# Three score banks and one shared ring of two PSUM banks in an attention and experts kernel

**Profile.** How to read it: one execution, slowest core, us unless ns; L and a number is a source line. 1 busy time by engine, 2 the same in 40 slices (tenths; PEclk the granted TensorE clock), 3 DMA queues, 4 the chain that set the end, 5 groups by cost and what they waited for, 6 DMA issues and landing times.

```text
span 973.4 us, 18680 instructions
## 1 busy us (share of the span) xinstructions
PE 730.4 (75%) x5729; PEld 532.5 (55%) x5729; DVE 686.5 (71%) x1894; ACT 625.8 (64%) x1631; POOL 574.6 (59%) x787
## 2 busy tenths in 40 slices
PE   2578687777577688886896878887886799879580
PEld 1455454444344466665665656654665677678580
DVE  3487867776977578788886777888785887465551
ACT  3499868987598678776885777766785576220110
POOL 5457546645588665454876777636965478317413
PEclk8599999898899799998998999898997999789785
DMA  3812202100131225432443443432534355779851
GB/s 92 257 54 67 66 16 52 50 28 28 52 128 44 71 78 158 123 118 63 134 150 109 116 135 115 124 96 71 162 127 125 102 172 172 249 215 289 283 186 40
DMA packets 95447, 114.78 MB, mean 118 GB/s; under 512 B 11076, under 2 KB 62839, under 8 KB 95351
## 3 DMA queue, kind: packets, MB, share of 16 engines
q1 hardware_dynamic: 88086, 103.65, 34.7%
q0 software_dynamic: 4096, 8.40, 2.7%
q10 hardware_dynamic: 3168, 1.57, 0.5%
HBM read 89.39 MB, written 24.71 MB: 117 GB/s over the span
## 4 chain that ended last, share of the span: by engine, by line
PE 40%; DVE 19%; ACT 12%; issue 10%; POOL 9%; DMA 6%; SPq 3%; ACTq 0%; POOLq 0%; DVEq 0%; PEldq 0%
PE tbank L1135 8%; PE misc L1150 8%; ACT ering L824 6%; DVE modt L876 5%; PE sbank L1216 5%; PE moebank L1202 5%; PE moebank L1189 5%; ACT tring L745 4%; POOL ering L612 3%; DVE nmax L935 3%; PE misc L1163 2%; POOL w2f L685 2%; DVE w2f L955 2%; POOL slot_in L675 2%; DMA w2f<-slot_out,sidx 2%
## 5 line engine op out<-in xcount | busy, mean ns | idle before, releaser
L612 POOL TENSOR_TENSOR ering<-ering,rden 128x512 f32<-128x512 f32 (+3 forms) x512 | 355.4, 720 | 262.8 <-DVE rden L863 261.1
L935 DVE TENSOR_REDUCE nmax<-sbank 128x1 f32<-128x512 f32 (+3 forms) x512 | 236.7, 484 | 127.4 <-PE sbank L1218 123.7
L824 ACT ACTIVATE ering<-sbank,nmax 128x512 f32<-128x512 f32 (+3 forms) x512 | 267.2, 535 | 70.8 <-DVE nmax L935 69.2
L745 ACT ACTIVATE tring<-tbank,hb,hs 128x512 f32<-128x512 f32 (+1 forms) x384 | 271.7, 710 | 55.6 <-PE tbank L1135 51.0
L1135 PE MATMUL tbank<-ident,ering 128*128 128x128 f32 x1280 | 223.3, 292 | 48.7 <-DVE modt L876 38.3
L876 DVE SCALAR_TENSOR_TENSOR modt<-tring,ha,tbank 128x512 f32<-128x512 f32 (+1 forms) x384 | 247.5, 646 | 1.8 <-DMA slot_in<-modt 1.8
L1216 PE MATMUL sbank<-kstack,qstack 128*128 128x512 bf16 (+3 forms) x512 | 149.8, 319 | 109.6 <-ACT ering L824 90.2
L1135 PEld LDWEIGHTS tbank<-ident,ering 128*128 128x128 f32 x1280 | 147.8, 150 | 91.2 <-issue 37.4
L1216 PEld LDWEIGHTS sbank<-kstack,qstack 128*128 128x128 bf16 x512 | 52.0, 102 | 188.1 <-ACT ering L824 133.0
L824 ACT ACTIVATION_READ_ACCUMULATOR ering<-sbank,nmax 128x1 f32 x512 | 109.6, 214 | 0.0
L1218 PE MATMUL sbank<-causal,identb 128*128 128x128 bf16 x512 | 103.6, 229 | 0.0
(11 more groups left out here) (173 smaller groups left out, 825.1 us busy)
## 6 DMA issues: line engine op xcount, KB each, us to landing
wt<-w_folded SPq DMA_DIRECT2D x80, 320.0 KB, 3.5
wt<-L_ffn_W_pack SPq DMA_DIRECT2D x80, 258.0 KB, 2.8
qstack<-q_scratch SPq DMA_DIRECT2D x192, 32.0 KB
ering<-w_folded SPq DMA_DIRECT2D x19, 320.0 KB, 5.0
xg<-slot_in SPq DMA_DIRECT2D x21, 256.0 KB, 3.5
slot_out<-yb SPq DMA_DIRECT2D x21, 256.0 KB, 4.0
ering<-L_ffn_W_pack SPq DMA_DIRECT2D x19, 258.0 KB, 4.1
q_scratch<-qpart SPq DMA_DIRECT2D x24, 128.0 KB
```

The source lines that it names most:

```text
L612: g.tensor_tensor(e, e, rden[:, n % ERING, i:i + 1].to_broadcast([P, w]), ALU.mult).then_inc(s_prob, 1)
L745: a.activation(tring[:, m % TRING, 0:w], tbank[:, c, 0:w], ACT.Tanh, bias=hb[:, n % H:n % H + 1], scale=hs[:, n % H:n % H + 1]).then_inc(s ...
L824: a.activation(ering[:, n % ERING, P_OFF[q]:P_OFF[q] + w], sbank[:, (CHUNKS * n + Q_BANK[i]) % 2, Q_COL[i]:Q_COL[i] + w], ACT.Exp, bias=nm ...
L935: v.tensor_reduce(nmax[:, n % ERING, i:i + 1], sbank[:, (CHUNKS * n + Q_BANK[i]) % 2, Q_COL[i]:Q_COL[i] + w], AX.X, ALU.max, negate=True). ...
```

**Old kernel.**

| | before |
|---|---|
| median of 3 runs | 977.85 us (977.5 to 978.57) |
| the profiled execution: time / span | 976.04 us / 973.4 us |
| TensorE busy | 730.4 us, 75% of the span |
| VectorE busy | 686.5 us, 71% |
| ScalarE busy | 625.8 us, 64% |
| GpSimd busy | 574.6 us, 59% |
| mean granted TensorE clock | 0.907 |

**Task.**

```python
att   = softmax(where(causal, q @ k.T / sqrt(8), -inf))
fire  = sigmoid(softplus(steepness) * (att - 0.1 * abs(threshold)))
mod   = att * (fire + sigmoid(leak) * (1 - fire))
y     = (mod / (mod.sum(-1) + 1e-8)) @ v
x     = layernorm(x + y @ W_proj + b_proj)
h     = x @ W_in + b_in
route = top 2 of softmax(h @ W_gate + b_gate), normalised
moe   = sum_e route[e] * (relu(h @ W1[e] + b1[e]) @ W2[e] + b2[e])
out   = layernorm(x + moe @ W_out + b_out)
```

**Patch.** The scores get three banks, one for each of a head's three bank contents, and are written two steps ahead. `moebank` is gone: up, down, and the folding of weights take their banks from the ring `misc` of two banks, for which each use has a first step and a number of steps; a table gives each use the bank that has come free, and the use before it in that bank, whose reader TensorE waits for. Tiles, transposes of slots and foldings are moved to steps where a bank is free. In a step ScalarE does tanh and exp first and the copies out of `misc` after them. Late tiles' down products alternate between two transpose banks. The third unit's slots are scattered every 2 steps (3 before) and the second unit's tiles are spaced 5 steps (5.5 before).

```diff
-BANK_FREED_AT = [-1, 0, 0, 1]
+BANK_FREED_AT = [-3, -1, -1, 0]
+SBANKS, TBANKS, RBANKS = 3, 3, 2
-SCORES_LAG, T_LAG, TANH_LAG, STT_LAG = -1, 7, 8, 10
+SCORES_LAG, T_LAG, TANH_LAG, STT_LAG = -2, 7, 8, 10
-SCATTER_EVERY = [3, 3, 3, 2, 1]
+SCATTER_EVERY = [3, 3, 2, 2, 1]
-TILE_EVERY = [5.5, 5.5, 3, 2, 2]
+TILE_EVERY = [5.5, 5, 3, 2, 2]
+def place(step, name, which, back=False):
+    while step in TAKEN or max(BUSY[step], BUSY[step + 1]) >= RBANKS:
+        step += -1 if back else 1
+    TAKEN.add(step)
+    BUSY.update((step, step + 1))
+    USES.append((step, 2, name, which))
+    return step
...
+for e in range(E):
+    FOLD_AT.append(place(6 if not e else max(6 + 6 * e, FOLD2_AT[-1] + 1), "turn", e))
+    FOLD2_AT.append(place(FOLD_AT[-1] + 2, "fold", e))
...
-        ats.append(t0 if not j else ats[0] + int(TILE_EVERY[u] * j) if ats[-1] < LATE_AT else ats[-1] + 2)
+        at = t0 if not j else int(ats[0] + TILE_EVERY[u] * j) if ats[-1] < LATE_AT else ats[-1] + 2
+        if j and at < LATE_AT:
+            at = max(at, ats[-1] + 3, downs[-1] - 1)
+        if j % XG == 0:
+            XTS.append((place(at - 3, "xt", (u, j // XG), back=(at >= LATE_AT)), u, j // XG))
+            at = max(at, XTS[-1][0] + 2)
+        if at < LATE_AT:
+            at = place(at, "up", (u, j))
+            downs.append(place(at + 3, "down", (u, j)))
+        else:
+            downs.append(at + 4)
+        ats.append(at)
...
+    RELU_AT.append([at + 1 for at in ats])
+    KEEP_AT.append([at + 1 for at in downs])
...
+for at, steps, name, which in USES:
+    free = [n for n in range(RBANKS) if held[n][0] <= at]
+    n = max(free, key=lambda n: (-held[n][0], n))
+    BANK[name, which], PREVIOUS[name, which] = n, held[n][1]
+    held[n] = (at + steps, (name, which))
...
-        sbank = ps("sbank", [P, 2, 512])
-        tbank = ps("tbank", [P, CHUNKS, 512])
-        moebank = ps("moebank", [P, 512])
-        misc = ps("misc", [P, 2, 512])
+        sbank = ps("sbank", [P, SBANKS, 512])
+        tbank = ps("tbank", [P, TBANKS, 512])
+        misc = ps("misc", [P, RBANKS, 512])
...
+            # ScalarE, in a step: the copies of wiT and of the foldings, then
+                for c in range(CHUNKS):
+                    ...
+                        tanh(n, c)
+                for i in STEP_TILES[sub] if n < HEADS else []:
+                    ...
+                    a.activation(ering[...], sbank[:, Q_BANK[i], Q_COL[i]:Q_COL[i] + w], ACT.Exp, ...)
                 for gr in range(NG):
                     for b in at_batch(step, PV_AT[gr] + 4):
                         misc_copy(f"pv{gr}", b, yraw[:, :])
...
             def misc_free(name, which):
-                n = misc_use(name, which)
-                if n > 2:
-                    pe.wait_ge(misc_emptied[n % 2], misc_turn(name, which) - 1)
+                if PREVIOUS[name, which]:
+                    last, k = PREVIOUS[name, which]
+                    if last == "up":
+                        pe.wait_ge(s_mid, TILE0[k[0]] + k[1] + 1)
+                    elif last == "down":
+                        pe.wait_ge(s_keep, TILE0[k[0]] + k[1] + 1)
+                    ...
+                    else:
+                        pe.wait_ge(misc_emptied[misc_bank(last, k)], misc_turn(last, k))
...
             def up(u, j):
                 if n < LATE_TILE:
-                    if n:
-                        pe.wait_ge(s_keep, n)
+                    misc_free("up", (u, j))
...
             def down(u, j):
+                if n < LATE_TILE:
+                    misc_free("down", (u, j))
```

More of the change, by code:

```diff
@@ L3 @@
 from concourse import mybir
+import collections
 from contextlib import ExitStack
@@ L77 @@
 IDS_AT = [r + 8 for r in ROUTE_AT]
-SCATTER_EVERY = [3, 3, 3, 2, 1]
+SCATTER_EVERY = [3, 3, 2, 2, 1]
 SCATTER_AT = [[r + 9 + d * i for i in range(2 * n)] for r, d, n in zip(ROUTE_AT, SCATTER_EVERY, NU)]
-TILE_EVERY = [5.5, 5.5, 3, 2, 2]
 LATE_AT = STEPS * B + 12
-TILE_AT = []
+TILE_EVERY = [5.5, 5, 3, 2, 2]
+FOLD_AT, FOLD2_AT = [], []
+C2_AT = STEPS + 5
+USES = [(-9, 1, "vec", 0), (-8, 1, "xT", 0), (-7, 1, "q", 0), (-6, 1, "k", 0), (-5, 1, "v", 0),
+        (2, 1, "wiT", 0), (3, 2, "wgf", 0)]
+for b in range(B):
+    o = STEPS * b
+    if b:
+        USES += [(o + XT_AT, 2, "xT", b), (o + Q_AT, 2, "q", b), (o + K_AT, 2, "k", b), (o + V_AT, 2, "v", b)]
+    USES += [(o + at, 5, f"pv{g}", b) for g, at in enumerate(PV_AT)] + [(o + at, 2, f"yt{g}", b) for g, at in enumerate(YT_AT)]
+    USES += [(o + YOT_AT, 2, "yT", b), (o + PROJ_AT, 2, "proj", b), (o + T1T_AT, 2, "t1T", b), (o + H_AT, 2, "h", b),
+             (o + GATE_AT, 2, "gate", b)]
+USES += [(at, 2, "cnt", u) for u, at in enumerate(CNT_AT)]
+USES += [(C2_AT, 2, "turn", E), (C2_AT + 2, 9, "fold", E)]
+TAKEN = {use[0] for use in USES}
+assert len(TAKEN) == len(USES)
+BUSY = collections.Counter(at + i for at, steps, _, _ in USES for i in range(steps))
+assert max(BUSY.values()) <= RBANKS
+def place(step, name, which, back=False):
[8 more added lines that the diff above has]
+    FOLD2_AT.append(place(FOLD_AT[-1] + 2, "fold", e))
+TILE_AT, RELU_AT, DOWN_AT, KEEP_AT = [], [], [], []
+XTS = []
 for u in range(len(UNITS)):
@@ L88 @@
         t0 = max(t0, LATE_AT)
-    ats = []
+    ats, downs = [], []
     for j in range(TILES[u]):
-        ats.append(t0 if not j else ats[0] + int(TILE_EVERY[u] * j) if ats[-1] < LATE_AT else ats[-1] + 2)
+        at = t0 if not j else int(ats[0] + TILE_EVERY[u] * j) if ats[-1] < LATE_AT else ats[-1] + 2
[10 more added lines that the diff above has]
+        ats.append(at)
     TILE_AT.append(ats)
-def lags(at, u):
-    return (1, 4, 5) if at >= LATE_AT else (2, 4, 5) if TILE_EVERY[u] > 5 else (1, 2, 3)
-RELU_AT, DOWN_AT, KEEP_AT = [[[at + lags(at, u)[k] for at in TILE_AT[u]] for u in range(len(UNITS))] for k in range(3)]
+    DOWN_AT.append(downs)
+    RELU_AT.append([at + 1 for at in ats])
+    KEEP_AT.append([at + 1 for at in downs])
 LATE_TILE = sum(at < LATE_AT for ats in TILE_AT for at in ats)
+for ats in (TILE_AT, DOWN_AT):
+    flat_ats = [at for u in ats for at in u]
+    assert flat_ats == sorted(flat_ats)
+XTS.sort()
+assert [(u, g) for _, u, g in XTS] == sorted((u, g) for _, u, g in XTS)
 XLOAD_AT = [s[-1] + 1 for s in SCATTER_AT]
@@ L114 @@
 T1B_AT = [STEPS * b + 97 for b in range(B)]
-FOLD_AT = [6 + 7 * e for e in range(E)]
-C2_AT = STEPS + 6
 END = max(LN2B_AT) + 4
[L121 to L143, removed]
+USES.sort(key=lambda use: use[0])
+BANK, PREVIOUS = {}, {}
+held = [(-99, None)] * RBANKS
+for at, steps, name, which in USES:
+    free = [n for n in range(RBANKS) if held[n][0] <= at]
+    assert free, (at, name, which)
+    n = max(free, key=lambda n: (-held[n][0], n))
+    BANK[name, which], PREVIOUS[name, which] = n, held[n][1]
+    held[n] = (at + steps, (name, which))
+COUNTED = [[(name, which) for _, _, name, which in USES if BANK[name, which] == n and name not in ("up", "down", "turn", "fold", "wiT", "wgf")]
+           for n in range(RBANKS)]
+TURN = {use: i + 1 for uses in COUNTED for i, use in enumerate(uses)}
 XT_OF = [(u, g) for u in range(len(UNITS)) for g in range(GROUPS[u])]
@@ L160 @@
              for j in range(TILES[u])] for u in range(len(UNITS))]
-def misc_use(name, which):
-    return USE_NO[name, which]
 def misc_bank(name, which):
-    return USE_NO[name, which] % 2
+    return BANK[name, which]
 def misc_turn(name, which):
-    return (USE_NO[name, which] + 1) // 2
+    return TURN[name, which]
 def mod_place(n):
@@ L333, in weights, with up_bank, down_bank @@
             return ering[:, :, :].rearrange("p r n -> p (r n)")[:, start + first:start + last]
[L335 to L341, removed]
+        def up_bank(u, j):
+            n = TILE0[u] + j
+            return sbank[:, n % 2, :] if n >= LATE_TILE else misc[:, misc_bank("up", (u, j)), :]
+        def down_bank(u, j):
+            n = TILE0[u] + j
+            return (tbank[:, n % 2, :] if n >= LATE_TILE else misc[:, misc_bank("down", (u, j)), :])[:, 0:C]
         qk_dram = [nc.dram_tensor(f"{n}_scratch", (B, 3, HD, H, T), BF16).ap() for n in "qk"]
@@ L369, in build @@
         s_c2st = sem("s_c2st")
-        misc_filled = [sem(f"misc_filled{n}") for n in range(2)]
-        misc_emptied = [sem(f"misc_emptied{n}") for n in range(2)]
+        misc_filled = [sem(f"misc_filled{n}") for n in range(RBANKS)]
+        misc_emptied = [sem(f"misc_emptied{n}") for n in range(RBANKS)]
         s_q32 = sem("s_q32")
@@ L526, in _ @@
                 for e in range(E):
-                    if step == FOLD_AT[e] + 5:
+                    if step == FOLD2_AT[e] + 3:
                         sp.wait_ge(s_folded, e + 1)
@@ L767, in _ @@
                             a.dma_start(out_t[b], osb[:, :, :]).then_inc(s_out, 16)
+                if step == 2:
+                    act.wait_ge(s_wiT, 1)
+                    a.activation(wiT[:, :], misc[:, misc_bank("wiT", 0), 0:C], ACT.Copy).then_inc(s_wiT, 1)
+                for e in range(E):
```

(98 more changed lines are left out.)

**Outcome.** Run time went down by 3.3%.

| | before | after |
|---|---|---|
| median | 978.21 us (977.5 to 980.19, 4 runs) | 947.24 us (941.75 to 949.71, 4 runs) |
| ratio after / before | | 0.9673, 95% interval 0.9626 to 0.9719 |
| span of the profiled execution | 973.4 us | 940.0 us |
| TensorE / VectorE / ScalarE / GpSimd busy | 730.4 / 686.5 / 625.8 / 574.6 us | 702.2 / 679.0 / 622.7 / 575.2 us |
| mean granted TensorE clock | 0.907 | 0.908 |

The account below looks back on a forecast made before the run. It took attention to be bound by TensorE, held back above all by waiting for score banks. Terms -33, -8, +12 and +7 us summed to -22 us, giving 956 us, 8 times in 10 between 935 and 981.

Parts of the forecast that it names:

- What keeps TensorE from being full is above all the wait for a score bank: During attention, TensorE is the busiest engine; its scores stood 81.6 us behind ScalarE's exp, between 100 and 850 us.
- The third bank and the lead: Scores in attention: most of TensorE's 81.6 us bank wait goes, part returns behind tanh and modulate, 40% is kept: -33 us.
- The order of ScalarE's copies: Copies last in a step in attention: the weighted values' turn, one step behind, waits 32 times 0.4 us: +12 us.
- Tiles behind attention: About three tiles of the third unit move behind attention, each costing 2.4 us of TensorE there: +7 us.
- The second bank for the experts: Expert tiles: the 16.0 us wait of up on the single expert bank is halved by a second bank: -8 us.
- The rival: Expert tiles, value products and turns all wait on the ring for late copies: +70 against -41 us; slower by over 0.2%: 0.23.

Follow-up runs that it names:

- the last experiments: Two runs on another chip: kernel before with ScalarE's copies last, 961.71 us; kernel after with two score banks, one step of lead, copies first, 977.75 us.

**Why the time fell, and where the prediction was right and wrong.**

The main cause is the path of the scores: three banks and two steps of lead. With the ring in place and ScalarE's copies first, giving the scores two banks and one step of lead took 977.75 us, and three banks and two steps 946.73 us (ratios to the kernel before 0.9990 and 0.9678, intervals far apart). That is 31 us, the whole gain. The medians of the kernels:

| | no ring, scores 2 banks, 1 ahead | ring, 2 banks, 1 ahead | ring, 3 banks, 1 ahead | ring, 3 banks, 2 ahead |
|---|---|---|---|---|
| copies first in a step | 978.21 (before) | 977.75 | not tried | 946.73 |
| copies last | 961.71 | 965.96 | 957.64 | 947.24 (after) |

**What keeps TensorE from being full is above all the wait for a score bank: half right.** That attention is bound by waits more than by TensorE's work fits the runs. Moving seven expert tiles out of the old kernel's attention took 11.5 us of up and down products out of it, and in the profiled execution attention ended at 819.3 us in place of 819.9. But the wait for a bank is not the one that the time follows. With the ring and the copies first, the change of the scores' path gained 31 us while TensorE's wait for a score bank fell only from 82.1 to 72.9 us. VectorE's wait for scores in front of the maxima fell from 97.0 to 17.3 us. Over all kernels it falls roughly with the time, and TensorE's wait for a bank doesn't:

| kernel | median | VectorE waits for scores | TensorE waits for a score bank |
|---|---|---|---|
| before, seven tiles late | 991.34 us | 103.2 us | 91.4 us |
| before | 978.21 us | 99.8 us | 81.6 us |
| ring alone, copies first | 977.75 us | 97.0 us | 82.1 us |
| ring, 2 banks, 1 ahead, copies last | 965.96 us | 79.5 us | 63.3 us |
| before, copies last | 961.71 us | 85.5 us | 61.0 us |
| ring, 3 banks, 1 ahead, copies last | 957.64 us | 69.5 us | 2.2 us |
| after | 947.24 us | 16.9 us | 44.2 us |
| after, copies first | 946.73 us | 17.3 us | 72.9 us |

That early scores keep VectorE going, and through its modulate TensorE, is the reading that fits these waits; no run varied VectorE by itself.

**The third bank and the lead, -33 us: the size came out, in part by luck.** The runs give -31 us at copies first, and -19 us at copies last (965.96 to 947.24 us). The forecast took 40% of TensorE's 81.6 us wait as gain, on the ground that most of it goes and part comes back behind tanh and modulate; the 40% rested on no row. In the kernel after 44.2 of TensorE's 81.6 us are left, so it did not mostly go, and with three banks and one step of lead it was 2.2 us (0.8 and 1.4 in front of the two matmuls that write a bank) and the kernel took 957.64 us, 10 us more than with two steps. That kernel also had the waits that were forecast in its place: TensorE's wait for VectorE's modulate was 83.6 us there and 39.2 us with two steps.

**The order of ScalarE's copies, 32 turns of the weighted values waiting 0.4 us each behind a late copy, +12 us: this step failed.** The wait is there, 11.8 us in 13 times. But with the copies put back first it is gone and the kernel takes 946.73 us against 947.24, so the order as a whole cost nothing. The prediction had named the stall that a copy at the head of a step brings, 49.4 us, and gave its end no term. In the kernel before, putting the copies last and changing nothing else gained 18 us (979.96 to 961.71), and with the ring, two score banks and one step of lead it gained 12 us (977.75 to 965.96). With three banks and two steps the order no longer matters. So the gains of the two parts don't add: with the ring in place the scores' path gains 31 us alone, the order 12 us alone, and both together 31. That they heal the same stall is the likely reason. The Trainium skill's page "Perfetto Trace Analysis", section "Tensor Engine Instruction (MATMUL, LD_WEIGHTS)", says that ScalarE, VectorE and GpSimd take their instructions strictly in order. The trace agrees: before, the copy stood 49.4 us for TensorE with the exps behind it.

**Tiles behind attention, three tiles at 2.4 us, +7 us: mis-sized.** The count was wrong: seven moved (64 to 57 ahead of the end of attention), and 7 x 2.4 = 17 us. In the old kernel the move of seven cost 12 us of the median (979.07 to 991.34 us). From the last exp to the end it took 153.5 and 155.4 us in the two kernels with 64 early tiles, and 168.7 to 174.0 us in the six with 57, 13 to 21 us more. The price of 2.4 us a tile fits that size, but as TensorE's work it doesn't fill it: behind the last exp TensorE's busy time grew from 102.8 to 108.3 us in the kernel after and 110.8 us in the old kernel with the move. The rest of the longer stretch is idle TensorE, in part in front of down behind VectorE's minimum (15.3 us before, 24.4 after); what else sets it is not shown.

**The second bank for the experts, -8 us: right in direction, mis-sized.** The wait of up behind the one expert bank, 16.0 us, is gone. With seven tiles late in both, the kernel without the ring took 1.0135 and the one with it 0.9990 of the time before (intervals 1.0086 to 1.0184 and 0.9964 to 1.0015). So the ring with its new places of the tiles is worth 14 us; the two were not parted. The late tiles take about as much away again, and in this change the ring gains nothing on balance; it pays for the third score bank. The Trainium skill's page "PSUM — Partial Sum Buffer", section "Specifications (TRN2)", gives eight banks per partition. The allocations agree with that: 2 + 3 + 1 + 2 before and 3 + 3 + 2 after, eight in both.

**The sum.** -33 - 8 + 12 + 7 = -22 us was forecast, -31 measured, 947.24 us against 956. The scores' term was good to 2 us. The ring, the order and the late tiles were put at +11 us together and came to about nothing (-14, 0 and +13 us in the runs, by their ratios), and that is the difference; the order is its largest part.

**The rival, every ring use waiting for a copy, about 1000 us: did not come.** After the change the groups of up and down in the ring had 3.9 and 2.5 us of idle TensorE before them in all.

Three things stay open. The first is how the 19 us between two banks with one step and three with two (copies last) part between bank and lead, as the intervals of the kernels with 965.96 and 957.64 us overlap (ratios 0.9798 to 0.9912 and 0.9756 to 0.9874). The second is the kernel with three banks, one step and copies first. The third is the whole change with the seven tiles kept ahead of the end of attention, where up to the 12 us that their move cost in the old kernel might lie. The last two were not tried.

**What to carry to other kernels.**

When a few engines pass tiles in a ring, ask first how many steps lie between a buffer's fill and its next fill, and how long before its reader's turn it is filled: bank count and lead gave 31 us here. The total of a wait is not its price: the wait for a bank could be all but removed (81.6 to 2.2 us) in a kernel that was still 10 us slower than one with 44.2 us of it. Look also at the wait of the engine that reads the banks. Before a large rebuild, try the cheapest reordering alone: putting ScalarE's copies behind its exps gave 18 us, more than half of the whole. Work that fits into an engine's waits can be nearly free where it is and cost where it is moved to (12 us for seven tiles here), so count the moved tiles by running the table, not by eye.

**What the runs showed of the hardware.**

The mean granted TensorE clock was 0.896 to 0.911 in the profiled executions of the eight kernels, so it explains none of the 31 us (0.907 before, 0.908 after). A profile can lack records of matmuls: five of the eight hold only 62 to 66 of the 128 score matmuls of 512 columns, so differences of TensorE's busy time between kernels of some 25 us can be such gaps. The scatter was larger than the first runs of the kernel before had shown: single runs of the kernel after lay between 941.75 and 949.71 us and those of the kernel with two score banks, one step and copies last between 956.01 and 969.18 us, where the first four of the kernel before lay within 3 us and the 13 beside the last experiments between 972.63 and 983.57 us. Splits of a few us taken from one profiled execution are good to no more than that.
